# Two sequences on one core, their stretches of work interleaved in another order

**Profile.** The page is one execution under the profiler, slowest core; times in us unless marked ns, Lnnn a source line. Parts: engine busy times, 40 slices in busy tenths (PEclk is TensorE's granted clock), DMA queues, the critical chain, the costliest instruction groups (busy, mean ns, idle before and its releaser), DMA issues.

```text
span 207.3 us, 4222 instructions; the slowest of 8 cores (203.9 to 207.3 us)
## 1 busy us (share of the span) xinstructions
PE 181.6 (88%) x1564; PEld 152.2 (73%) x1564; DVE 143.2 (69%) x439; ACT 121.0 (58%) x277; POOL 64.5 (31%) x74
## 2 busy tenths in 40 slices
PE   2769579987899988899998878898999999999994
PEld 2624465674778766767876676777999999999993
DVE  2289985866487864679786345669589999937522
ACT  2244853863687656687552974448655573587840
POOL 0266543260560512100435692101031007650000
PEclk9999996999999999999999889999999999999999
DMA  5999990020009001000020004600000000000001
GB/s 96 288 308 317 327 312 31 5 49 0 0 3 370 39 20 32 0 3 0 5 51 0 5 0 149 259 0 5 0 2 0 3 0 2 3 0 3 0 0 51
DMA packets 5394, 14.19 MB, mean 68 GB/s; under 512 B 461, under 2 KB 3327, under 8 KB 4991
## 3 DMA queue, kind: packets, MB, share of 16 engines
q1 hardware_dynamic: 4511, 7.66, 12.3%
q0 software_dynamic: 576, 5.68, 7.9%
q10 hardware_dynamic: 288, 0.59, 1.1%
HBM read 12.60 MB, written 0.26 MB: 62 GB/s over the span
## 4 chain that ended last, share of the span: by engine, by line
PE 67%; DVE 13%; ACT 11%; DMA 4%; issue 3%; SPq 0%; POOL 0%; DVEq 0%; ACTq 0%
PE ps L909 56%; PE ps L916 6%; PE ps L912 4%; DMA x<-x 4%; ACT qkT L507 2%; DVE ge L796 2%; DVE newt L646 1%; ACT bufA L494 1%; ACT bufB L512 1%; DVE bufB L627 1%; ACT bufC L524 1%; DVE qk_n L742 1%; DVE stats L654 1%; DVE xn L668 1%; DVE hT L784 1%
## 5 line engine op out<-in xcount | busy, mean ns | idle before, releaser
L380 POOL TENSOR_TENSOR bufA<-bufB,tab_sin 128x512 f32<-128x512 f32 x16 | 24.7, 1553 | 46.4 <-DVE qk_n L743 23.5
L587 ACT ACTIVATE qkT<-ps,small 128x256 f32<-128x256 f32 x64 | 25.7, 474 | 9.4 <-PE ps L909 9.3
L909 PE MATMUL ps<-m_w,qkT 128*128 128x128 f32 x256 | 30.9, 276 | 0.0
L909 PEld LDWEIGHTS ps<-m_w,qkT 128*128 128x128 f32 x256 | 29.7, 192 | 0.2
L909 PE MATMUL ps<-x_hi,m_w_hi 128*128 128x256 f32 x64 | 20.2, 316 | 0.0
L909 PE MATMUL ps<-x_hi,m_w_lo 128*128 128x256 f32 x64 | 17.9, 280 | 0.0
L909 PE MATMUL ps<-x_lo,m_w_hi 128*128 128x256 f32 x64 | 17.9, 280 | 0.0
L858 DVE SCALAR_TENSOR_TENSOR fast<-ps,comb,fast 128x128 f32<-128x128 f32 x32 | 9.6, 344 | 10.7 <-PE ps L909 10.5
L912 PE MATMUL ps<-ident,bufB 128*128 128x128 f32 x104 | 15.1, 278 | 1.4 <-DVE bufB L627 1.4
L909 PEld LDWEIGHTS ps<-qkT 64*128 64x128 f32 (+1 forms) x256 | 12.3, 162 | 5.3 <-issue 3.4
L766 DVE TENSOR_REDUCE ssq<-ps 128x8 f32<-128x1024 f32 x8 | 9.7, 1217 | 8.6 <-PE ps L909 8.6
(11 more groups left out here) (203 smaller groups left out, 434.9 us busy)
## 6 DMA issues: line engine op xcount, KB each, us to landing
m_w_hi<-in_m_w POOLq DMA_DIRECT2D x1, 2048.0 KB, 17.1
m_w<-in_m_w SPq DMA_DIRECT2D x1, 2048.0 KB, 8.2
m_w<-in_m_w POOLq DMA_DIRECT2D x1, 2048.0 KB, 8.7
vmix<-v SPq DMA_DIRECT2D x8, 130.0 KB, 2.3
m_w<-in_wqkv SPq DMA_DIRECT2D x1, 768.0 KB, 21.5
wqkv_hi<-in_wqkv POOLq DMA_DIRECT2D x1, 768.0 KB, 10.7
m_w<-in_w SPq DMA_DIRECT2D x1, 684.0 KB, 13.2
w_hi<-in_w POOLq DMA_DIRECT2D x1, 684.0 KB, 9.5
```

The source lines that it names most:

```text
L380: return nc.gpsimd.tensor_tensor(bufA[:, j, hs].rearrange("p h (a n) -> p h a n", a=2), halves[:, :, ::-1], tab, ALU.mult)
L587: last = nc.scalar.activation(hbuf[:, s, a % 2, 2 * t + i, :], bank[:, 1 - t, S * i:S * (i + 1)], ACT.Relu, bias=m_b1[:, a, 2 * t + i:2 * ...
L909: return nc.tensor.matmul(out, a, b, start=start, stop=stop, skip_group_check=shared)
```

**Starting point.**

| what | value |
|---|---|
| time, median of 3 runs | 208.93 us (208.57 to 209.45) |
| profiled execution, span of the slowest core | 207.3 us |
| spans of the eight cores | 203.9 to 207.3 us |
| PE busy | 181.6 us, 88% |
| DVE busy | 143.2 us, 69% |
| ACT busy | 121.0 us, 58% |
| POOL busy | 64.5 us, 31% |
| chain that ended last | PE 67%, DVE 13%, ACT 11%, DMA 4%, issue 3% |

**Reference program.**

```python
x = hidden_states                       # 16 sequences x 256 tokens x 128
xn = layernorm(x)
x = x + fast_weights(xn) + local_attention_network(xn)   # the second has 2 layers
xn = layernorm(x)
x = x + attention(xn) + mixture(xn)

# a layer: qkv, unit q and k, rotary, windowed softmax attention, wo,
#   layer norm, gated MLP (gelu), residual
# attention: causal + compressed (mean of 4 keys) + sparse softmax
#   (the 64 largest scores of a row, found 8 at a time), averaged, wo
# mixture: 8 experts 128 -> 512 -> 128 with relu, the best two of a token weighted
```

**Patch.** The diff, cut to the lists of PE and DVE:

```diff
-TURNS = {
...
+ORDER = {
+    "PE": """
+        0turn_x00 0qk00 0qk01 1turn_x00 1qk00 0v00 1fw_q00 0v01 1v00 0turn00 0turn01 0sim00 0sim01 1qk01 1v01 0turn_p00
+        0turn_p01 0pv00 0pv01 0fw_turn00 0turn_o00 0turn_o01 0wo00 1turn00 0ln00 1turn01 0fw_up00 0ln_out00 1sim00
+        0gate00 1sim01 0down00 0fw_down00 1turn_p00 0qk10 1turn_p01 1pv00 1pv01 0qk11 1fw_turn00 1turn_o00 1turn_o01
+        0v10 1wo00 0v11 1ln00 0turn10 1fw_up00 1ln_out00 0sim10 1gate00 0turn11 1down00 0sim11 1qk10 1fw_down00
+        0turn_p10 1qk11 0turn_p11 0pv10 0pv11 1v10 0turn_o10 0turn_o11 1v11 0wo10 1turn10 0ln10 1turn11 1sim10
+        0ln_out10 1sim11 0gate10 1turn_p10 0down10 1turn_p11 0x100 1pv10 1pv11 0y00 1turn_o10 1turn_o11 0project00
+        1wo10 0scores00 0scores01 1ln10 0up00 0up01 0turn_comb00 0up10 0up11 0expert_bias00 0up20 1ln_out10 0out00
+        1gate10 0out10 0up21 1down10 0up30 1x100 0up31 0up40 0out20 1y00 0up41 1project00 0out30 0up50 0up51 1scores00
+        0out40 1scores01 1up00 1up01 1turn_comb00 1up10 1up11 1expert_bias00 1out00 0up60 1up20 1up21 1out10 1up30
+        0up61 1up31 0up70 1up40 1out20 1up41 0out50 1out30 1up50 1up51 0turn_w00 1out40 0up71 1up60 0out60 1up61
+        1turn_w00 1out50 1up70 1turn_w10 0turn_w10 1out60 0attend00 1attend00 1up71 0out70 0attend_out00 1attend_out00
+        1out70""",
+    "DVE": """
+        0start00 0turn_x00 1start00 1turn_x00 0norm00 0norm01 0unit00 0rot00 0unit01 0rot01 1fw_norm00 1norm00 0sim00
+        1unit00 0sim01 1fw_unit00 1norm01 0mean00 0mean01 1rot00 1unit01 1rot01 0wo00 0ln00 0ln_out00 0fw_act00
+        0product00 1sim00 1sim01 0down00 0fw_down00 1mean00 1mean01 0norm10 0norm11 0unit10 0rot10 1wo00 1ln00 0unit11
+        1ln_out00 0rot11 1fw_act00 0sim10 1product00 1down00 0sim11 1fw_down00 1norm10 1unit10 0mean10 0mean11 1norm11
+        1rot10 1unit11 0wo10 1rot11 0ln10 0ln_out10 1sim10 1sim11 0product10 0down10 0x100 1mean10 0y00 1mean11
+        0project00 0route00 0compress00 1wo10 0combine00 1ln10 0top00 1ln_out10 0top01 0top02 0expert_bias00 0add00
+        0top03 1product10 1down10 0add10 1x100 1y00 0top04 0add20 1project00 1route00 1compress00 0add30 0top05 0top06
+        1combine00 0add40 1top00 1top01 1top02 1expert_bias00 1add00 0top07 1top03 1top04 1add10 0mix00 1top05 1top06
+        1add20 1top07 1add30 0add50 0mix10 1mix00 1add40 1mix10 1add50 1add60 0add60 0attend_out00 1attend_out00 0add70
+        1add70""",
...
-            for step in beats(TURNS["PE"]):
+            for step in beats(ORDER["PE"]):
...
-                    nc.vector.tensor_copy(g_l[:, js], bank[:, MISC, S:S + TILES * EXPERTS].rearrange("p (t e) -> p t e", t=TILES))
+                    link(nc.vector.tensor_copy(g_l[:, js], bank[:, MISC, S:S + TILES * EXPERTS].rearrange("p (t e) -> p t e", t=TILES)))
```

More of the change, by code:

```diff
@@ L45 @@
                   a_wq=P, a_wk=P, a_wv=P, a_wo=P)
[L48 to L55, removed]
@@ L59 @@
[L59 to L69, removed]
@@ L71 @@
[L71 to L77, removed]
-N_SPLITS = len(SPLITS)
-SPLITS = SPLITS + [("load_w2", 0, 0)]
-STRANDS = {"a": (0, MAIN), "b": (1, MAIN), "e": (1, FAST_QUERIES), "f": (0, FAST_WEIGHTS), "g": (1, FAST_WEIGHTS), "p": (0, ATTENTION), "q": (1, ATTENTION),
-           "m": (0, MIXTURE), "n": (1, MIXTURE), "w": (0, SPLITS)}
@@ L93, in beats @@
[L93 to L98, removed]
+ORDER = {
[23 more added lines that the diff above has]
+        1add70""",
+    "Activation": """
+        0start00 0turn_x00 1start00 0qk00 0qk01 1turn_x00 0norm00 0norm01 1qk00 0v00 0v01 1fw_q00 0turn00 0turn01
+        1norm00 1fw_norm00 0exp00 1qk01 0exp01 0turn_p00 0turn_p01 1norm01 0turn_o00 0turn_o01 1v00 1v01 0fw_turn00
+        0wo00 1turn00 0ln00 1turn01 0gate00 1exp00 0down00 1exp01 1turn_p00 1turn_p01 0qk10 0qk11 1turn_o00 1turn_o01
+        0norm10 0norm11 1wo00 0v10 0v11 1ln00 1fw_turn00 0turn10 1gate00 0turn11 1down00 0exp10 1qk10 0exp11 0turn_p10
+        1norm10 0turn_p11 1qk11 0turn_o10 0turn_o11 1norm11 1v10 1v11 0wo10 1turn10 0ln10 1turn11 0ln_out10 1exp10
+        0gate10 1exp11 1turn_p10 1turn_p11 0x100 0y00 1turn_o10 1turn_o11 0project00 0route00 1wo10 0scores00 0scores01
+        0up00 0up01 1ln10 0turn_comb00 0up10 0up11 1ln_out10 1gate10 0up20 0up21 0up30 1x100 0up31 1y00 0up40 0up41
+        1project00 1route00 0up50 1scores00 1scores01 1up00 1up01 0up51 1turn_comb00 1up10 1up11 1up20 0up60 1up21
+        0soft00 1up30 1up31 1up40 1up41 0up61 0up70 0soft10 1up50 1soft00 1up51 1up60 0turn_w00 1soft10 1up61 0up71
+        1turn_w00 0turn_w10 1turn_w10 0attend00 1attend00 1up70 1up71""",
+    "Pool": """
+        0norm00 0rot00 0rot01 1norm00 0split_w100 0split_w101 1rot00 0split_w110 0split_w111 1rot01 0split_qkv10
+        0split_qkv11 0split_qkv12 0ln_out00 0split_up00 0split_up10 0split_up20 0split_up30 0split_up40 0norm10
+        0split_up50 0rot10 1ln_out00 0rot11 1norm10 0split_up60 1rot10 0split_up70 0load_w200 1rot11 0ln_out10 0y00
+        0scores00 0scores01 1ln_out10 1y00 0sparse00 1scores00 1scores01 0sparse10 1sparse00 1sparse10""",
+}
@@ L101, in build, with beats @@
+def beats(order):
+    return [(int(word[0]), word[1:-2], int(word[-2]), int(word[-1])) for word in order.split()]
+SPLITS = [("split_w1", l, h) for l in range(DEPTH) for h in range(2)] + [("split_qkv", DEPTH - 1, k) for k in range(3)]
+SPLITS += [("split_up", e, 0) for e in range(EXPERTS)]
+N_SPLITS = len(SPLITS)
 def build(nc, x_d, out_d, w):
@@ L443, in beat @@
                     nc.gpsimd.tensor_tensor(wrk[j], wrk[j], raw[j][:, 0:S], ALU.mult).then_inc(gs["sp_ready"][s], 1)
-            for step in beats(TURNS["Pool"]):
+            for step in beats(ORDER["Pool"]):
                 beat(*step)
@@ L604, in beat @@
                     nc.scalar.copy(a_oT[:, s, :], bank[:, MISC, S:2 * S]).then_inc(g["at_ready"], 1)
-            for step in beats(TURNS["Activation"]):
+            for step in beats(ORDER["Activation"]):
                 beat(*step)
@@ L901, in beat @@
                        ).then_inc(g["att_added"], 1)
-            for step in beats(TURNS["DVE"]):
+            for step in beats(ORDER["DVE"]):
                 beat(*step)
```

**Estimate beforehand.** The prediction took PE to bound the kernel almost everywhere, so only its idle time could be won: 208.9 us less 7 us of closed gaps plus 3 us of new waits, about 204.9 us, range 201.4 to 208.2 us.

**After the run.** The edit cost 4.2% of the run time.

The new lists take 217.71 us (median of 4 executions, 217.05 to 218.32) against 208.75 us for the kernel before (208.32 to 209.45): a ratio of 1.042, 95% interval 1.038 to 1.046, so 4.2% slower.

A forecast was written before the change was run, and what follows sets the result against it.

The forecast's parts named there:

- What bounds it: Whole kernel: PE bounds it almost everywhere, busy 181.6 of 207.3 us, so only time in which PE stands still can be won.
- I count nothing for it: Stretches with gaps, 20 to 40 us: they also show a lower clock, 0.91; no gain or loss was counted.
- The gaps that close, 7 us: PE's waits in the first layer and at 100 to 150 us: the new list fills several, some 7 us won.
- 3 us given back: PE's list as a whole: the same fillers are taken from elsewhere, so new waits cost 3 us.
- the 2.2 us that sim waited for the transposed halves: First layer: sim follows both turns, so each half's copy runs under the other's transposes, closing 2.2 us.
- the condition attached to it: First layer's turns: the 2.2 us is won only if the second rotation is ready by then.
- the 0.8 us at the second layer's sim: At 100 to 150 us: both turns move ahead of 1sim10, covering 0.8 us.
- the 0.7 us ahead of ln_out: At 100 to 150 us: experts of sequence 0 move ahead of 1ln_out10, covering 0.7 us.
- the 0.7 us at the transposes of hT: At 100 to 150 us: experts of sequence 0 also cover the 0.7 us wait at the transposes of hT.
- The 0.9 us at y: At 100 to 150 us: pv and a turn move ahead of 0y00, covering 0.9 us.
- The 1.7 us for xn: First layer's norm: 1turn00 and 1turn01 ahead of 0ln00 and 0ln_out00 were to cover its 1.7 us.
- The way to lose: Kernel's end: last mix some 5 us late on full DVE, PE waits, end at 210.5 us; slower by over 0.5%: 0.09.

**Why the prediction was wrong.**

The prediction was 204.9 us, in a range of 201.4 to 208.2 us, with 0.80 on faster; measured were 217.71 us. The main cause of the slowdown is PE's clock. PE's list lets the second query and key product of sequence 0 follow the first without a pause, eight wide fp32 records in 3.7 us where four were followed by 1.72 us of standing still, and 1 us later the clock is down to 0.81 for 160 us. Cores fall to 0.81 in pairs, 13 of 16 pairs in four executions. On the same program the cores that fall end at 214.5 us on the median, those that do not at 204.6 us. The cause was isolated from both sides: the new opening of PE alone, on the old lists, made the kernel 9% slower (228.5 against 209.1 us, 13 of 16 pairs fallen), and two unused products put into that pause, with every beat in its old place, made it 9% slower too (227.7 against 209.0 us, 12 of 16 pairs). Of the kernel before, run beside them, 3 of 56 pairs fell.

Point by point:

- *What bounds it.* That PE bounds the kernel held: with the clock at 0.81 PE's busy time grew from 181.6 to 200.1 us and the span followed, from 207.3 to 216.2 us.
- *The clock ("I count nothing for it").* This is the step that failed most. The prediction looked at the clock only as something that gaps lower (0.91 at 20 to 40 us), put it at nothing, and so held the price of a matmul fixed while it changed when matmuls run. What it put at nothing measured 18.5 us of PE's busy time in the profile, and 10 us in the time of a core. The profile before shows the clock at 0.91 to 1.00 in every 20 us with the pauses in, and no row of it says what it would be without them; the forecast had no rival in which a filled pause costs anything. The Trainium skill, "TensorE: Matmul & The Clock Gate", in its part on the clock gate, says to budget 1.95 GHz, which is 13/16, for sustained dense matmuls on all cores; it would have given such a rival, and the level 0.81 in the trace agrees.
- *The gaps that close, 7 us, and 3 us given back.* In the slowed kernel PE does stand still for 9.6 us less, but mostly because a slower PE needs longer for what hides a wait: with only PE's opening back in the old order, two cores fell in the profiled execution and their waits sum to 8.7 and 9.7 us, those of the six others to 17.1 to 20.7 us. At full clock the two terms cancel. With the new lists, but the opening and the first values of sequence 1 back in the old order, and no core fallen, PE's waits summed to 20.3 us against 18.8 us before, and the kernel took 210.2 and 211.4 us against 209.0 us. So what is given back was sized at 3 us and is about as large as what closes. The six cores of the new kernel itself that did not fall end at 204.6 us on the median, against 205.2 us before. This step failed as well: without any fall the kernel would have missed the forecast gain of 4 us.
- *Single gaps*, read in the same run of the new lists with those two places put back. With sim behind both turns, the 2.2 us that sim waited for the transposed halves did go, but the condition attached to it failed: the second rotation is not ready, and the turn waits 1.7 us for GpSimd. Between 100 and 150 us the 0.8 us at the second layer's sim, the 0.7 us ahead of ln_out and the 0.7 us at the transposes of hT closed as said. The 0.9 us at y was to be covered by a pv and a turn; the list does put 1pv11 ahead of 0y00, but takes 1turn_p11 out to a place ahead of 0x100, and the wait is 1.3 us. Down's wait for ge went from 1.2 to 1.9 us.
- *A row misread.* The 1.7 us for xn that the prediction gave to the first layer's norm and had 1turn00 and 1turn01 cover is the wait of 1turn_x00 in the opening (the helper of the plain transposes, L912; ln_out uses the other one, L916). The new list covers it with 0qk01. It is the very pause whose filling brought the clock down, and it came back as 2.0 us of waiting for xT. The norm's own wait, at 0ln_out00, was 1.2 us and is 2.5 us in that run without a fall: its transposes start 52.65 us into the span in both profiles, and PE only gets there earlier.
- *The way to lose.* It was put down to the last mix coming late on VectorE, 210.5 us. It does not: the mix ends 12.8 us before the end of the span (12.3 us before), although it waits 1.47 us for ScalarE. The kernel lost in a way that was not listed. Nor do that rival's terms give its 210.5 us: a mix done 5 us after 194.96 us and 8.7 us of work make 208.7 us, and 211.6 us with the 2.9 us that the profile before has behind PE's last matmul.

What stays open: why the new lists fall more often than the old ones even with the old opening (11 of 52 pairs in three such kernels, against 4 of 76 for the old lists without the stretch), why some pairs run the eight records and do not fall, and what exactly is too much. Length alone is not it: the kernel before runs ten such records in a row from 13.9 us, 4.7 us long, and seldom falls.

**What to carry to other kernels.**

Before you fill an idle stretch of PE, look at the granted clock of every core, and time the filled version on all cores at once: an order that closes gaps can change the price of every matmul, and then the sum of gaps says nothing. In this kernel a pause of 1.7 us between wide fp32 products near the start was worth more than the work put into it. And count a closed wait as won only after you have followed what the engine waits for next; here some closed for good, and others grew until the sum was as large as before.

**What the runs showed of the hardware.**

- A core that falls to 0.81 is back at 1.00 about 160 us later (159 to 161 us on all 22 cores that fell in four profiled kernels), but for dips to 0.50: 14.8 to 174.4 us on the slowest core of the new kernel, 21.3 to 182.2 us on that of the old lists with the new opening, 14.0 to 173.0 us on core 6 with the pause filled. So a fall in the opening costs nearly the whole kernel, and the clock comes back while PE runs without gaps (busy for 10.00 of 10 us at 180 to 190 us in the second of these).
- Cores fall in pairs, not by die: with the pause filled cores 0, 1, 6 and 7 fell and 2 to 5 did not. The Trainium skill, "TensorE: Matmul & The Clock Gate", in its part on the clock gate, lets the limit take a whole die and hold while the load lasts; these runs differ in both, and the measurement decides.
- At 0.81 the new lists lose less than the old: their fallen cores end at 212.5 to 216.2 us, those of the old lists with the new opening at 219.7 to 228.9 us. What is within 1 to 3 us at full clock is some 9 us apart at 0.81 (medians 214.5 and 223.8 us); on cores without a dip to 0.50 it is 212.9 and 213.1 against 220.3 us. So an order that is no better at one speed of PE can be better at another; why was not taken apart.
